# VectorE's order of work in the shared layers, four low parts of the first group, and the last waits of the store queue

## The edit

Three edits. `LATE` becomes a value for each group: 4 for the first, 8 as before for the second, so that in layer 2 of the first group the low parts of tiles 4 to 7 are made inside the layer, and those of tiles 0 to 3 after it. In the shared layers of both groups VectorE's list has `next_weights(2)` behind `product_lo` and the T3 difference instead of ahead of them, and the four first `finish_sum` ahead of the low parts of T2 and T3, the T4 difference between them; ScalarE copies the high part of the first low-rank product ahead of `next_weights(2)`. On SyncE the 16 waits for the earlier stores stand ahead of the wait for the last four stores.

```diff
@@ -38,7 +38,7 @@
 WIDE_GROUPS = (0, 1)
-LATE = OT
+LATE = (HT, OT)
 FIRST_UNITS = [(0, 0), (1, 0), (2, 0), (0, 1), (1, 1), (2, 1)]
@@ -155,7 +155,7 @@
 def split_at(g, layer, t):
     if layer == 2 and g in WIDE_GROUPS:
-        t = (t - LATE) % TILES
+        t = (t - LATE[g]) % TILES
     return own_tiles(g, layer) + t + 1
@@ -526,10 +526,10 @@
                 sp.wait_ge(sum_done, sum_at(GROUPS - 1, 3, (half, j), m))
                 sp.dma_start(out[((GROUPS - 1) * HALVES + j - 1) * OT + o, :, :], val_tile(o, j - 1)).then_inc(
                     last_stored, 16)
-            sp.wait_ge(last_stored, 16 * HT)
             for t in range(TILES):
                 last = t in [tile_at(0, HT + m) for m in M_ORDER]
                 sp.wait_ge(stored[t], 16 * (GROUPS - 1 if last else GROUPS))
+            sp.wait_ge(last_stored, 16 * HT)
         @block.gpsimd
         def _(pool):
@@ -802,8 +802,8 @@
                 next_weights(g, layer, 1)
                 for m in range(HT):
                     begin_sum(g, layer, "A11", m)
+                product_hi(g, layer, 0)
                 next_weights(g, layer, 2)
-                product_hi(g, layer, 0)
                 product_hi(g, layer, 1)
                 for i in range(2):
                     t_part_hi(g, layer, 2, i)
@@ -1103,7 +1103,7 @@
                                 drain_low(g, layer, t - 1)
                             else:
                                 result_lo(g, layer, t - 1)
-                    if t and (layer == 0 or g in WIDE_GROUPS and t > LATE):
+                    if t and (layer == 0 or g in WIDE_GROUPS and t > LATE[g]):
                         result_lo(g, layer, t - 1)
                     if layer == 0 and g == 0:
                         for o in range(OT):
@@ -1140,7 +1140,7 @@
             def shared(g, layer):
                 next_group = layer == 3 and g + 1 < GROUPS
                 if layer == 3 and g in WIDE_GROUPS:
-                    for t in range(LATE):
+                    for t in range(LATE[g]):
                         result_lo(g, 2, t)
                 for i in range(2):
@@ -1151,22 +1151,23 @@
                 for i in range(2):
                     t_lo(g, layer, 0, i)
                 next_weights(g, layer, 1)
-                next_weights(g, layer, 2)
+
                 product_lo(g, layer, 0)
                 product_lo(g, layer, 1)
                 for i in range(2):
                     t_sum(g, layer, 2, i)
-                for i in range(2):
-                    t_sum(g, layer, 3, i)
-                for i in range(2):
-                    t_lo(g, layer, 1, i)
+                next_weights(g, layer, 2)
                 finish_sum(g, layer, 0)
                 finish_sum(g, layer, 1)
                 for i in range(2):
+                    t_sum(g, layer, 3, i)
+                finish_sum(g, layer, 2)
+                finish_sum(g, layer, 3)
+                for i in range(2):
+                    t_lo(g, layer, 1, i)
+                for i in range(2):
                     t_lo(g, layer, 2, i)
                 next_weights(g, layer, 3)
-                finish_sum(g, layer, 2)
-                finish_sum(g, layer, 3)
                 for i in range(2):
                     t_lo(g, layer, 3, i)
                 next_weights(g, layer, 4)
```

## The program it belongs to

```python
x = x + einsum('bsi,boi->bso', x, w0[ids0])                       # layer 0
x = x + einsum('bti,oi->bto', x, W1) + b1 + 2.0 * (x @ A1[ids1]) @ B1[ids1]   # layer 1, rank 16
x = x + einsum('bsi,oi->bso', x, W2) + b2 \
      + coeff[:, None, None] * einsum('bsi,bio->bso', x, 2 * mask - 1)        # layer 2
x = x + einsum('bsd,od->bso', x, W3) + b3 + (x @ A3[ids3].T) @ B3[ids3].T     # layer 3, rank 16
```

## Baseline

| | before |
|---|---|
| median of 3 runs | 725.16 us |
| the profiled execution: its own time, its span | 725.12 us, 723.3 us |
| PE busy | 713.8 us (99% of the span) |
| VectorE busy (637 instructions) | 553.9 us (77%) |
| ScalarE busy | 401.6 us (56%) |
| chain that ended last | PE 93%, VectorE 5%, DMA 1%, issue 1% |
| DMA | 201.04 MB, mean 278 GB/s |
| granted TensorE clock | 1.00 in all twelve 60 us windows |

### One profiled run, no edit

One profiled execution on the slowest core, in us unless ns is written; L12 is line 12 of the kernel. 1 busy time (PEld: TensorE's weight loads), 2 busy tenths in 40 slices (PEclk: granted clock), 3 DMA queues, 4 the chain that ended last, 5 costly groups with the idle time before them and its releaser, 6 DMA issues.

```text
span 723.3 us, 10132 instructions
## 1 busy us (share of the span) xinstructions
PE 713.8 (99%) x3789; PEld 612.8 (85%) x3789; DVE 553.9 (77%) x637; ACT 401.6 (56%) x504; POOL 109.5 (15%) x208
## 2 busy tenths in 40 slices
PE   8999999999999999899999999999999999999998
PEld 6888888888888888778888888888888888888886
DVE  6999789939899998993849797572289999678022
ACT  6665455455699874645336553433358999443210
POOL 2004011141021101141331060000001211001010
DMA  9988998697699778499998699935547998754432
GB/s 327 368 313 241 374 379 349 223 364 273 240 305 356 282 241 312 175 308 405 411 412 294 203 284 398 409 121 214 177 146 249 345 317 258 256 204 175 173 129 105
DMA packets 62803, 201.04 MB, mean 278 GB/s; under 512 B 8146, under 2 KB 16082, under 8 KB 62754
## 3 DMA queue, kind: packets, MB, share of 16 engines
q1 hardware_dynamic: 43954, 132.40, 51.0%
q0 software_dynamic: 18256, 67.47, 26.0%
q10 hardware_dynamic: 544, 0.52, 0.2%
HBM read 153.70 MB, written 46.66 MB: 277 GB/s over the span
## 4 chain that ended last, share of the span: by engine, by line
PE 93%; DVE 5%; DMA 1%; issue 1%; ACT 0%; SPq 0%; DVEq 0%
PE bank_pair L1279 16%; PE bank_pair L1349 16%; PE bank_pair L1261 13%; PE bank_pair L1262 13%; PE bank_pair L1263 13%; PE bank_pair L1359 8%; PE bank_pair L1293 8%; PE bank_pair L1383 3%; PE bank_pair L1390 2%; DVE act_f L1034 1%; DVE act L1039 1%; DVE act L981 1%; DVE w_lo L903 1%; DMA w_lo_f<-w_dram 1%; DVE val L1056 0%
## 5 line engine op out<-in xcount | busy, mean ns | idle before, releaser
L903 DVE TENSOR_TENSOR w_lo<-w_lo_f,w_hi 128x1024 fp32r<-128x1024 f32 x146 | 178.4, 1222 | 36.0 <-ACT w_hi L631 36.0
L631 ACT ACTIVATE w_hi<-w_lo_f 128x1024 fp32r<-128x1024 f32 (+1 forms) x150 | 155.9, 1043 | 83.6 <-PE bank_pair L1293 51.6
L1261 PE MATMUL bank_pair<-act,w_hi 128*128 128x512 f32 x448 | 175.0, 391 | 1.3 <-DVE act L1039 0.9
L1262 PE MATMUL bank_pair<-act,w_hi 128*128 128x512 f32 x448 | 174.7, 390 | 0.0
L1263 PE MATMUL bank_pair<-act,w_lo 128*128 128x512 f32 x448 | 174.3, 389 | 0.0
L1279 PE MATMUL bank_pair<-act,w_hi 128*128 128x512 f32 x512 | 129.0, 393 | 1.1 <-ACT w_hi L631 1.1
L1349 PE MATMUL bank_pair<-act,w_hi 128*128 128x512 f32 x512 | 128.2, 392 | 0.0
L631 ACT ACTIVATE act<-val 128x512 fp32r<-128x512 f32 x112 | 69.4, 627 | 74.4 <-DVE val L974 44.9
L1279 PEld LDWEIGHTS bank_pair<-act,w_hi 128*128 128x128 f32 x512 | 91.9, 189 | 18.6 <-ACT w_hi L631 1.8
L1349 PEld LDWEIGHTS bank_pair<-act,w_hi 128*128 128x128 f32 x512 | 92.1, 189 | 16.5
L628 ACT ACTIVATE val<-bank_pair,bias 128x512 f32<-128x512 f32 x96 | 63.7, 681 | 75.4 <-PE bank_pair L1263 69.4
(11 more groups left out here) (53 smaller groups left out, 530.4 us busy)
## 6 DMA issues: line engine op xcount, KB each, us to landing
w_lo_f<-w_dram SPq DMA_DIRECT2D x90, 512.0 KB, 6.8
w_lo_f<-mask_dram SPq DMA_DIRECT2D x64, 512.0 KB, 4.5
kept_hi<-w_hi POOLq DMA_DIRECT2D x28, 512.0 KB, 7.2
kept_lo<-w_lo POOLq DMA_DIRECT2D x28, 512.0 KB, 8.1
aux<-w_dram POOLq DMA_DIRECT2D x32, 448.0 KB, 4.4
w_lo<-kept_lo SPq DMA_DIRECT2D x28, 512.0 KB, 4.3
w_hi<-kept_hi SPq DMA_DIRECT2D x28, 512.0 KB, 4.7
kept_b<-lora_b POOLq DMA_DIRECT2D x32, 256.0 KB, 9.3
```

Source lines behind the costliest of these rows:

```text
L631: return nc.scalar.activation(dst, src, ACT.Copy, scale=scale)
L903: tt(lo_slot(u), src, hi_slot(u).bitcast(F32), ALU.subtract).then_inc(split_ready, 1)
L1261: nc.tensor.matmul(dst, lhs_hi, moving_hi, start=start, stop=False, skip_group_check=more)
L1262: nc.tensor.matmul(dst, lhs_hi, moving_lo, start=False, stop=False, skip_group_check=more)
```

## Forecast, written ahead of the run

PE was taken to bound the kernel, leaving only its idle time and the program's end to win: 725.16 - 3.2 (three waits) - 0.6 (last waits) = 721.4 us, range 720.8 to 723.5.

## Measured

Change in run time: -0.48%.

The changed kernel takes 721.70 us, the median of 5 runs (721.28 to 722.48), against 725.09 us (724.93 to 725.31, 5 runs) for the kernel before: 3.4 us less, ratio 0.9952 with a 95% interval of 0.9941 to 0.9964. The profiled execution took 722.34 us, its span is 720.5 us.

The account below looks back on a forecast made before the run.

Parts of the forecast that it names:

- All three waits go, 3.2 us: Shared layer 3, first group: PE's waits for VectorE of 1.9, 0.9 and 0.4 us were all expected to go, 3.2 us.
- Four low parts fewer, 2.4 us off VectorE's list, 1.3 us of them net: VectorE's list at layer 3, first group: four fewer low parts save 2.4 us; falling behind in layer 2 leaves about 1.3 us.
- The low-rank factor ready near 296.5 us, PE asks at 298.5: Layer 3, first group: moving next_weights(2) from ahead of the factor gives 2 to 3 us more, so it is ready before PE asks.
- The last waits moved ahead, 0.6 us: Program end: sixteen already satisfied waits, part of 0.9 us, overlap the last store when moved ahead, perhaps 0.6 us saved.
- Nothing is lost elsewhere: Whole kernel: implied only by the sum, which subtracts 3.2 and 0.6 us and adds no loss elsewhere.
- the prediction's own rival: Layer 2: VectorE passes 2.4 us to PE as late high parts, waits move to S2's operands; about 727.0 us; slower 0.03.

## Review

### Why the prediction was right, and which of its steps missed

The forecast was 721.4 us with 720.8 to 723.5 as its range; measured were 721.70 us.

**Main cause.** PE bounds the kernel and, past the program's start, was idle in one place only: in layer 3 of the first group it waited for VectorE three times, 1.9, 0.9 and 0.4 us. The changed kernel waits there for nothing. Between two of PE's own matmuls, the last low-rank output of layer 1 and that of layer 3 of the first group, 180.88 us became 176.86: 4.02 us. The new order of the lists carries all of it: with the eight low parts put off as before, the kernel had the same 176.86 us and took 721.88 us, against 725.69 us for the kernel before on that chip. The last waits stood in their new order there too, which is worth nothing that shows.

**All three waits go, 3.2 us.** They went, and the count was too small. The idle time of the profile adds up to 3.2 us where the time between those two matmuls shrank by 4.0; so 0.8 us of the stalls do not appear as idle. The starts of the matmuls show where they are. PE's matmuls start 0.23 us apart in a full stretch, with windows of 0.39 us: the last window ahead of a wait covers 0.16 us of it, 0.5 us in the three (the first wait is 2.05 us by the starts, 298.42 to 300.47 us, and 1.90 us of idle time). The other 0.3 us are the first matmuls behind each wait, 0.07 to 0.11 us further apart than elsewhere. The Trainium skill, Perfetto Trace Analysis, section Tensor Engine Instruction (MATMUL, LD_WEIGHTS), has the end of a matmul's profiled window as an estimate. The windows here, which reach 0.16 us past the start of the next matmul, agree with that.

**Four low parts fewer, 2.4 us off VectorE's list, 1.3 us of them net.** Right: the list behind them began 1.14 us earlier. As an ingredient of the gain it was superfluous. Alone it shortened the first wait from 1.9 to 0.6 us and the layers by 1.28 us, but with the new order in place it adds nothing.

**The low-rank factor ready near 296.5 us, PE asks at 298.5.** Right: its low part ran from 293.76 to 296.55 us and PE used it at 298.25. What the prediction did not see is that this half of the reorder, next_weights(2) behind the factor and nothing else, loses. With it alone the kernel took 728.39 us against 725.27: the work of VectorE ahead of the first sum is the same, so PE waited 3.1 us for that sum instead of 1.9 and 0.9, and in layer 1 VectorE stood idle for up to 2.25 us ahead of a product that was not there yet. The other half, the sums ahead of the low parts of T2 and T3, took PE's stretch from the third low-rank output to the layer's end from 62.26 to 60.38 us by itself. Only both together clear the list.

**The last waits moved ahead, 0.6 us.** This step missed. The prediction had 16 waits that are already satisfied fill most of the time behind the last store's own wait, with no row that prices such a wait. From the start of the last store's issue to the end of the span 2.39 us passed before and 2.45 us after; with this edit alone 2.47 us, and the time was 725.40 against 725.69 us (ratio 0.9998, 0.9989 to 1.0007). Waits that are already satisfied were not what filled the 0.9 us behind the store's own wait; that is still there, 0.9 us, with nothing left to wait for.

**Nothing is lost elsewhere.** Not said, but implied by the sum. In the profiled execution of the changed kernel it does not hold: PE waits 1.1 us (1.33 us by the starts of its matmuls) for the first loaded high part of layer 1 in the second group. That load took 8.8 us in place of 7.3, with the DMA engines full in both (share 1.02). PE being 4.2 us ahead is not the reason, for the load was issued 4.20 us earlier too (443.64 against 447.84 us): 81.8 us after the end of the first group's layer 3 in both kernels, as SyncE's queue waits there for PE to be done with a buffer. PE is ready for it 89.62 us after that end. The load landed at 89.1 us before, 0.5 us in time, and at 90.6 us after.

The landing time varies in the other kernels as well. With four low parts put off instead of eight and nothing else changed, PE waited 0.3 us there; with the last waits alone 0.6 us, though PE was not ahead; with the new order and eight low parts put off no wait shows (0.3 us by the starts). So the load was on the edge before the change, and whether the change makes slow landings more frequent no run shows. With each high part issued ahead of the low part next to it, the load was issued 0.35 us earlier, landed in 7.4 us and was not waited for, and the kernel took 720.97 us. Its ratio to the kernel before is 0.9933 (0.9920 to 0.9947), that of the changed kernel 0.9952 (0.9941 to 0.9964): the intervals overlap, so a gain from this edit is not shown. The Trainium skill, DMA: Bandwidth & Descriptors, section Queues, rings and completion order, has each DMA engine consume one ring in order and take turns between rings by packets. By that, putting the urgent load first in its own queue should help; the 0.35 us of the earlier issue are what the runs show of it, and which packets came between in the slow case no run shows.

**The account.** 0.6 us for the last waits that did not come, 0.8 us more from the three waits than counted, and up to 1.3 us given back to a load, now and then: the errors nearly cancel, and the forecast is 0.3 us off. That it is so close is in part luck; that the three waits go, and why, was right. With the prediction's own rival, VectorE's delay in layer 2 passed on to PE, there was nothing: PE has no wait there in the changed kernel, none for S2's operands in layer 3 either, and the two layers take 176.86 us with four low parts put off and with eight.

### What to carry to other kernels

Several waits of the limiting engine for one in-order list are one lag seen at several points: count the work in the list ahead of each item that is waited for, and move items until every one of them is early; clearing the first wait alone only hands it to the next, and can cost more than it cost before. An item moved up must also have its own inputs by then, or it blocks all that stands behind it. A load that lands 0.5 us ahead of its use while the DMA engines are full is late in some executions, with or without the change: before such a wait is put down to a change, compare when the load was issued and how long it took, before and after.

### What the runs showed of the hardware

- The granted clock of TensorE can fall after a wait of only 1.9 us: in one execution it stood at a mean of 0.65 from 300 to 304 us, and at 0.50 from 302 to 304 us, after PE had idled 1.9 us. In the profile of the kernel before the same wait left it at 1.00, and so did a wait of 2.6 us at that place in another kernel. After a wait of 3.1 us it was 0.50 from 312 to 314 us. A wait can so cost more than it shows, or hide the ones behind it. The Trainium skill, TensorE: Matmul & The Clock Gate, section Part 1: The HAM clock gate (the "warmup" mystery), gives the clock as full or half, with idling as what halves it; the 0.50 agrees.
- One and the same 512 KB load, issued 81.8 us after the same matmul in seven profiles of seven kernels, took 7.2, 7.3, 7.4, 7.8, 8.1, 8.4 and 8.8 us to land. The share of the DMA engines was 1.02 both while it took 7.3 us and while it took 8.8 us.
- A stretch of PE's work without a wait repeated to 0.01 us: from layer 1 of the second group to the end it took 253.19 or 253.20 us in all eight profiles. A difference of 0.3 us between two marks is therefore a wait or a slower clock, not noise.
- A wait cost more than the idle time that the profile gives it: three waits with 3.2 us of idle time lengthened the time between two matmuls by 4.0 us.
